# A Mamba-2 layer and a mixture of experts: where GpSimd waits, who subtracts chunk 3, and when squares, spread and raw loads come

### Which function is being tuned?

```python
x = x + layernorm(mamba2(layernorm(x)))      # in-projection, causal conv, scan in chunks, gated RMS norm, out-projection
h = layernorm(x)
probs = softmax(h @ router_w.T)              # 16 experts
top_vals, top_idx = top_k(probs, 4)
comb = zeros(N, 16); comb[n, top_idx] = top_vals / top_vals.sum(-1)
g = einsum('nh,ehi->eni', h, w_gate)         # 16 x 176 hidden columns
u = einsum('nh,ehi->eni', h, w_up)
y = einsum('eni,eih->enh', silu(g) * u, w_down)
routed = einsum('enh,ne->nh', y, comb)
shared = silu(h @ sh_gate) * (h @ sh_up) @ sh_down     # 704 hidden columns
x = x + layernorm(routed + sigmoid(h @ sh_gate_w) * shared)
```

### What was edited?

On GpSimd `skip(3)` goes ahead of `decay_c(2)`; after the low weights of chunk 0 it waits for the odd normalised quarter of the first half, then does `decay_c(3)` and the low weights of chunks 1 and 2. Chunk 3's low weights go to VectorE, between the statistics of the last two projected quarters. The last quarter's squares are no longer added up by GpSimd down to one tile: PE sums two tiles. PE does the last two sums of squares in the middle of step 2, no longer ahead of it. PE fills a gate bank of a shared step again once its silu has read it. The second logit rows, the spread of the first routed chunk, and the loads of raw chunk 9 and on, and VectorE's `hidden(2)`, change places.

```diff
@@
 EARLY = SHARED_CHUNKS
+DVE_LOW = 3
 SPLIT_AHEAD, SPLIT_ROUTED_AHEAD = 4, 3
 STEPS = [(c, half) for half in range(2) for c in range(SHARED_CHUNKS)] + [(c, None) for c in range(SHARED_CHUNKS, CHUNKS - 2)] + [(c, half) for half in range(2) for c in (CHUNKS - 2, CHUNKS - 1)]
@@
             return 16 * sum(spread_parts[i] for i in range(r % SPREAD_SLOTS, r + 1, SPREAD_SLOTS) if i)
+        def low_done(c):
+
+            if c == DVE_LOW:
+                return sem("w_lo_done_dve"), 1
+            return sem("w_lo_done"), c + (c < DVE_LOW)
+
         with nc.Block() as block:
             @block.sync
             def _(sp):
@@
                 def load_raw(c):
                     if c >= RAW_SLOTS:
-                        sp.wait_ge(sem("w_lo_done"), c - RAW_SLOTS + 1)
+                        sp.wait_ge(*low_done(c - RAW_SLOTS))
                     for dst_rows, src_rows, cols in raw_parts(c):
                         sp.dma_start(raw[c % RAW_SLOTS][dst_rows, cols], moe_w[c, src_rows, cols]).then_inc(sem(f"raw_loaded{c % RAW_SLOTS}"), 16)
@@
                     load_raw(c)
                 sp.wait_ge(sem("comb_t_done"), 1)
                 sp.dma_start(comb_dram, comb_t[:]).then_inc(sem("comb_stored"), 16)
+                load_raw(W_SLOTS + RAW_SLOTS)
                 sp.wait_ge(sem("comb_stored"), 16)
                 def load_spread(r):
@@
                         sp.dma_start(spread[r % SPREAD_SLOTS][rows, :], comb_dram[e:e + 1, :].to_broadcast(
                             [rows.stop - rows.start, SEQ])).then_inc(sem(f"spread_loaded{r % SPREAD_SLOTS}"), 16)
-                for r in range(1, SPREAD_SLOTS):
+                for r in range(1, ROUTED_CHUNKS):
                     load_spread(r)
-                for r in range(ROUTED_CHUNKS):
-                    if r >= SPREAD_SLOTS:
-                        load_spread(r)
                     if W_SLOTS + RAW_SLOTS + r < CHUNKS:
                         load_raw(W_SLOTS + RAW_SLOTS + r)
                 for q in range(QS):
@@
                     if q:
                         pool.wait_ge(sem("sq_sum_done"), q)
                     nc.gpsimd.tensor_tensor(sq_pair[:], ysq[q % 2][:, 0:2, :], ysq[q % 2][:, 2:4, :], ALU.add).then_inc(sem("sq_pair_done"), 1)
+                    if q == QS - 1:
+                        return
                     pool.wait_ge(sem("sq_pair_done"), q + 1)
                     if q >= 2:
@@
                 skip(2)
                 squares(0)
                 squares(1)
+                skip(3)
                 decay_c(2)
                 low_weights(0)
-                skip(3)
+                pool.wait_ge(sem("xn2_odd_done"), 1)
+                decay_c(3)
                 low_weights(1)
-                decay_c(3)
                 low_weights(2)
                 squares(2)
                 squares(3)
-                low_weights(3)
                 power_1()
                 low_weights(4)
                 power_2()
@@
                 squares(3)
                 for s in range(1, EARLY):
                     silu_gate(s)
+                    if s == EARLY - 1:
+                        route_rows(1)
                     hidden_high(s)
                     if s == EARLY - 4:
                         normalise()
                     if s == EARLY - 3:
                         route_rows(0)
                         high_x2(1)
-                route_rows(1)
                 for s in range(EARLY, len(STEPS)):
                     silu_gate(s)
                     if s == EARLY:
                         route_exps()
-                    if s == EARLY + 5:
+                    if s == FIRST_ROUTED:
                         spread_first()
                     hidden_high(s)
                     if s == EARLY + 3:
@@
                 def norm_quarter(i, j):
                     return nc.vector.scalar_tensor_tensor(xn2[:, j, :], x1[:, i * PAIR + j, :], mv2[:, j, 0:1], rs2[:, j:j + 1].to_broadcast([P, D_MODEL]), ALU.subtract, ALU.mult)
+
+                def low_weights_between():
+                    c = DVE_LOW
+                    dve.wait_ge(sem("w_hi_done"), c + 1)
+                    nc.vector.tensor_tensor(w_lo[slot_of(c)], raw[c % RAW_SLOTS], f32(w_hi[slot_of(c)]), ALU.subtract).then_inc(sem("w_lo_done_dve"), 1)
                 def low_x2(i):
                     dve.wait_ge(sem("x2_hi_done"), i + 1)
@@
                 hidden_low(0)
                 skip_path(3)
                 gate(3)
-                out_stats(1)
+                out_stats(1, low_weights_between)
                 hidden(1)
                 hidden_low(1)
                 residual(1)
+                hidden(2)
                 residual_stats(1)
-                hidden(2)
                 norm_stats(1)
                 hidden_low(2)
                 normalise(1)
@@
                 def sum_squares(q):
-                    pe.wait_ge(sem("sq_sum_done"), q + 1)
-                    nc.tensor.matmul(p_sq[q // PAIR][:, q % PAIR:q % PAIR + 1], sq_sum[q % 2][:], ones[:], start=True, stop=True, skip_group_check=True).then_inc(sem("sq_filled"), 1)
+                    dst = p_sq[q // PAIR][:, q % PAIR:q % PAIR + 1]
+                    if q < QS - 1:
+                        pe.wait_ge(sem("sq_sum_done"), q + 1)
+                        nc.tensor.matmul(dst, sq_sum[q % 2][:], ones[:], start=True, stop=True, skip_group_check=True).then_inc(sem("sq_filled"), 1)
+                        return
+                    pe.wait_ge(sem("sq_pair_done"), q + 1)
+                    nc.tensor.matmul(dst, sq_pair[:, 0, :], ones[:], start=True, stop=False, skip_group_check=True)
+                    nc.tensor.matmul(dst, sq_pair[:, 1, :], ones[:], start=False, stop=True, skip_group_check=True).then_inc(sem("sq_filled"), 1)
                 def turn_x2(i):
@@
                     c, half = STEPS[s]
                     b, cols = s % 2, columns(half)
                     hi, lo = w_hi[slot_of(c)], w_lo[slot_of(c)]
-                    pe.wait_ge(sem("w_lo_done"), c + 1)
+                    pe.wait_ge(*low_done(c))
                     def up_high_first():
@@
                     if s >= 2:
-                        pe.wait_ge(sem("h_lo_done" if is_half(s - 2) else "hidden_done"), s - 1)
+                        read = "h_lo_done" if is_half(s - 2) else "silu_g_done" if s - 2 < FIRST_ROUTED else "hidden_done"
+                        pe.wait_ge(sem(read), s - 1)
                     elif s == 1:
                         pe.wait_ge(sem("mix_done"), QS)
                     gate_or_up(p_g[b], G_OFF).then_inc(sem("g_filled"), 1)
@@
                 def rest_of_scan():
                     for q in range(PAIR, QS):
                         project_out(q)
+
+                def rest_of_squares():
                     for q in range(PAIR, QS):
                         sum_squares(q)
-                after_up = {1: rest_of_scan, EARLY + 2: lambda: mark(0), EARLY + 5: spread_first, FIRST_ROUTED: lambda: mark(1)}
+                after_up = {1: rest_of_scan, EARLY + 2: lambda: mark(0), FIRST_ROUTED: lambda: mark(1)}
                 def down_all(s):
                     half = STEPS[s][1]
                     down(s, range(QS) if half is None else range(half * PAIR, (half + 1) * PAIR)).then_inc(sem("down_done"), 1)
@@
                     down_all(EARLY - 2)
                     turn_logits()
-                amid_up = {1: lambda: scan_carried(QS - 1), EARLY: end_first_half, EARLY + 4: turn_comb}
+                amid_up = {1: lambda: scan_carried(QS - 1), 2: rest_of_squares, EARLY: end_first_half, EARLY + 4: turn_comb, FIRST_ROUTED: spread_first}
                 for s in range(LAST_WHOLE + 1):
                     if s == EARLY:
```

### Where does the old version spend its time?

How to read it: one execution, slowest core, us unless ns; L and a number is a source line. 1 busy time by engine, 2 the same in 40 slices (tenths; PEclk the granted TensorE clock), 3 DMA queues, 4 the chain that set the end, 5 groups by cost and what they waited for, 6 DMA issues and landing times.

```text
span 177.3 us, 2930 instructions; the slowest of 8 cores (175.1 to 177.3 us)
## 1 busy us (share of the span) xinstructions
PE 167.4 (94%) x1033; PEld 147.1 (83%) x1033; DVE 109.4 (62%) x242; ACT 92.4 (52%) x172; POOL 88.8 (50%) x84
## 2 busy tenths in 40 slices
PE   5999999996999999999999999999999999999990
PEld 4687877894999989988878888888888888889990
DVE  0579988878556669747266774455544444556674
ACT  3475999872752454484346544444444444443341
POOL 8389799579549500074164664444444444440022
PEclk9999999999699999999999999999999999999999
DMA  5871800003311430014857679785676689530003
GB/s 117 209 233 28 238 4 0 2 2 94 105 43 43 135 92 0 0 33 80 297 171 178 202 169 166 174 192 165 165 183 129 150 167 83 184 69 4 2 0 118
DMA packets 11215, 19.61 MB, mean 111 GB/s; under 512 B 1840, under 2 KB 4784, under 8 KB 11200
## 3 DMA queue, kind: packets, MB, share of 16 engines
q1 hardware_dynamic: 10768, 19.27, 44.6%
q10 hardware_dynamic: 432, 0.15, 0.4%
HBM read 18.86 MB, written 0.56 MB: 110 GB/s over the span
## 4 chain that ended last, share of the span: by engine, by line
PE 70%; DVE 10%; issue 6%; DMA 4%; ACT 3%; POOL 3%; SPq 2%; POOLq 0%; DVEq 0%; ACTq 0%
PE bank L1136 13%; PE bank L1138 12%; PE bank L1137 12%; PE bank L1445 5%; PE bank L1444 5%; PE bank L1443 5%; PE bank L1332 4%; PE bank L1150 4%; DMA win_raw<-in_moe 3%; PE bank L1292 2%; DVE bank L1042 2%; SPq L347 2%; DVE xn L926 1%; POOL win_lo L433 1%; PE bank L1178 1%
## 5 line engine op out<-in xcount | busy, mean ns | idle before, releaser
L433 POOL TENSOR_TENSOR w_lo<-win_raw,w_hi 128x768 fp32r<-128x768 f32 x15 | 27.9, 1858 | 33.3 <-ACT w_hi L591 33.3
L674 ACT ACTIVATE seg_hi<-bank 128x512 fp32r<-128x512 f32 (+2 forms) x36 | 18.1, 503 | 47.3 <-DVE bank L1042 47.3
L433 POOL TENSOR_TENSOR win_lo<-win_raw,win_hi 128x768 fp32r<-128x768 f32 (+1 forms) x13 | 23.5, 1805 | 24.7 <-ACT win_hi L591 23.9
L1055 DVE TENSOR_TENSOR seg_lo<-bank,seg_hi 128x512 fp32r<-128x512 f32 (+1 forms) x34 | 19.8, 581 | 17.3 <-ACT seg_hi L674 16.9
L1136 PE MATMUL bank<-xt_hi,win_hi 128*128 128x512 f32 (+1 forms) x80 | 29.0, 362 | 0.3 <-DVE bank L1042 0.3
L1039 DVE TENSOR_TENSOR weighted<-bank,spread 128x512 f32<-128x512 f32 (+1 forms) x24 | 15.5, 647 | 21.7 <-ACT bank L664 21.5
L1138 PE MATMUL bank<-xt_hi,win_lo 128*128 128x512 f32 (+1 forms) x80 | 28.4, 355 | 0.0
L1137 PE MATMUL bank<-xt_lo,win_hi 128*128 128x512 f32 (+1 forms) x80 | 28.3, 354 | 0.0
L1136 PE MATMUL bank<-xt_hi,w_hi 128*128 128x512 f32 (+1 forms) x74 | 26.4, 357 | 0.0
L1137 PE MATMUL bank<-xt_lo,w_hi 128*128 128x512 f32 (+1 forms) x74 | 25.9, 350 | 0.0
L1138 PE MATMUL bank<-xt_hi,w_lo 128*128 128x512 f32 (+1 forms) x74 | 25.8, 348 | 0.0
(11 more groups left out here) (212 smaller groups left out, 354.9 us busy)
## 6 DMA issues: line engine op xcount, KB each, us to landing
win_raw<-in_moe SPq DMA_DIRECT2D x27, 384.0 KB, 4.6
spread<-comb_scratch SPq DMA_DIRECT2D x7, 256.0 KB, 5.5
spread<-comb_scratch SPq DMA_DIRECT2D x4, 224.0 KB, 4.3
spread<-comb_scratch SPq DMA_DIRECT2D x4, 192.0 KB, 6.0
spread<-comb_scratch SPq DMA_DIRECT2D x4, 160.0 KB, 4.2
x_in<-in_x SPq DMA_DIRECT2D x2, 256.0 KB, 4.4
win_raw<-in_W_in SPq DMA_DIRECT2D x2, 256.0 KB, 6.7
win_raw<-in_W_in SPq DMA_DIRECT2D x1, 512.0 KB, 8.5
```

Source lines behind the costliest of these rows:

```text
L433: nc.gpsimd.tensor_tensor(w_lo[slot_of(c)][:, w_cols(c)], raw[c % RAW_SLOTS][:, w_cols(c)], f32(w_hi[slot_of(c)][:, w_cols(c)]), ALU.subtr ...
L674: nc.scalar.activation(h_hi[h_slot(s)][rows, cols], hidden_bank(s)[rows, cols], ACT.Copy).then_inc(sem("h_hi_done"), 1)
L1055: nc.vector.tensor_tensor(dst, hidden_bank(s)[rows, cols], f32(h_hi[h_slot(s)][rows, cols]), ALU.subtract).then_inc(sem("h_lo_done"), 1)
```

### What were the times without the change?

| what | value |
|---|---|
| profiled execution: its time / span of the slowest core (core 2) | 179.05 us / 177.3 us |
| busy PE / VectorE / ScalarE / GpSimd | 94% / 62% / 52% / 50% |
| span of cores 1, 2, 3, 7 | 177.0, 177.3, 177.1, 176.7 us |
| their granted clock in 44.0 to 47.5 us | 0.56, 0.52, 0.60, 0.67 |
| span of cores 0, 4, 5, 6 | 175.1, 175.6, 175.5, 175.4 us |
| their granted clock in 44.0 to 47.5 us | 1.00 each |
| PE busy in 66 to 78 us, core 2 | 11.68 of 12.00 us |
| second half's normalised quarters done (ScalarE) / PE starts their transposes | 60.61 us / 60.79 us |

### Did it help?

New time over old: 0.9849, so faster.

The kernel after takes 176.92 us (176.71 to 176.96), the kernel before 179.38 us (179.18 to 179.70) on the same chip: a ratio of 0.9849, 95% interval 0.9827 to 0.9871, or 2.46 us less. The forecast was 176.0 us, 3.5 us less.

What follows compares the result with a forecast made beforehand. The prediction took PE, busy 94% of the span, as the bound. Its terms, 1.45 + 1.7 + 0.6 + 0.3 - 0.5 = 3.5 us less, gave 176.0 us, 8 in 10 between 174.9 and 177.6.

Steps and rivals of the forecast that it cites:

- The quarter would take 0.48 us and PE's idle of 1.45 us would go.: Near 42 us, first half: with GpSimd waiting, VectorE's second normalised quarter takes 0.48 us; about 1.45 us off PE's path.
- The clock would stay up, for 1.7 us more.: Right behind PE's idle: without it no core's granted clock falls, so the slowest core gains about 1.7 us more.
- Two PE waits of 0.3 us each would go.: Logit rows ahead of the high part and the spread in mid-step remove PE waits of 0.3 and 0.3 us.
- The earlier chunk 9 may remove 0.3 us.: SyncE's loads: raw chunk 9, issued earlier, may remove another PE wait of 0.3 us.
- A new wait of 0.5 us at the second half's transposes.: Near 60.8 us: second half's normalisation comes later relative to PE, slack 0.2 us; a new wait of about 0.5 us.
- near 45.3 us: GpSimd's delayed low weights were to end near 45.3 us, before step 1 needs them.

### Why was the prediction right in its direction and 0.9 us too low?

The main cause of the 2.46 us is GpSimd's wait, with its new order around it. Without the wait a GpSimd subtraction from SBUF to SBUF shuts out VectorE's second normalised quarter (2.02 us instead of 0.48), PE idles 1.45 us, and behind the idle the clock falls on four of eight cores. With the wait alone the kernel took 177.99 us against 179.92; with all parts but the wait 179.24 against 179.92; with the wait and the earlier load of raw chunk 9 it took 177.64 against 180.63 on another chip, a ratio of 0.9851 (0.9787 to 0.9914) where the whole change has 0.9849.

Below, PE's way is the time from PE's first sums of squares, near 37 us, to ScalarE's last silu in the same trace. The forecast was added up from these steps:

- *The quarter would take 0.48 us and PE's idle of 1.45 us would go.* Right: the two quarters take 0.88 us, and PE starts step 0 of the feed-forward part 1.67 us earlier, counted from its first sums of squares on a core with a steady clock (8.53 to 6.86); a second idle of 0.17 us, for the first quarter, went too. The Trainium skill, SBUF — State Buffer, "Who interferes with whom", says that a VectorE operation with two SBUF inputs contends with a GpSimd operation that reads SBUF, and that the lock on the ports that they share is exclusive. The traces agree: before, the quarter ended 0.27 us behind GpSimd's subtraction, while VectorE's products with a PSUM operand kept their 0.69 us beside GpSimd.
- *The clock would stay up, for 1.7 us more.* Right in kind, and a little less in size. The clock fell to the lower of its two levels, 1.2 GHz, for most of 3.5 us on four cores before (mean 0.52 to 0.67), after 1.45 us of idle, and nowhere there in the kernel after. With the idle filled by six matmuls and nothing else changed, it stayed at 1.00 on all eight, and the time was 178.64 us against 179.92; the price of the fall was 1.4 to 1.6 us of way. The 1.7 was read from the spans, and those held some of the wait for raw chunk 9 too, which the forecast added once more. The Trainium skill, TensorE: Matmul & The Clock Gate, "What's actually happening", ties the gate to how busy PE has been recently. In this trace the same idle cost four cores and spared four; what decides between them stays open.
- *Two PE waits of 0.3 us each would go.* They went, and were worth nothing in the end. With the wait and the loads alone both were still there and PE's way was 128.56 to 128.59 us, against 128.59 to 128.60 with the whole change. In the whole change PE's way behind the second half's transposes is 0.44 us shorter than before (107.14 to 106.70 on core 6), and ahead of them 0.4 us is lost again. By the trace that loss goes to the squares in the middle of step 2, with two more matmuls, and a wait of about 0.15 us for hidden values; these were not taken out one by one. With all parts but the wait, PE's way was that of the kernel before to 0.05 us on the cores that kept their clock.
- *The earlier chunk 9 may remove 0.3 us.* Right in kind: it removed 0.5 us on the slowest core of before. It can be worth more: with the wait alone ScalarE stood up to 4.5 us for this load, PE up to 1.03 us, and the way of one core was 1.3 us longer. How late the load lands differs from core to core; with the idle only filled, so that PE was no earlier than before, four cores lost 0.3 to 1.0 us to it.
- *A new wait of 0.5 us at the second half's transposes.* This is the step that failed. There is no wait there, and 1.03 us is lost on the way to it: 0.40 to the lock itself, which moved; 0.40 to the squares and the hidden values, as above; 0.23 ahead of step 1, whose low weights end 8.4 us after PE's first sums of squares instead of 6.7. That is where the forecast had them (near 45.3 us), but not before step 1 needs them, as it said. The lock caught a VectorE product of 128x2 elements, the token offset, for 1.47 us instead of 0.15, since GpSimd's two delayed subtractions now run on to 47.46. With that product moved behind the last gate PE's way was 0.4 us shorter on every core. The forecast looked at what the delayed GpSimd work feeds, and not at what it runs beside.

In sum for a core with a steady clock: 1.67 - 0.23 - 0.80 + 0.44 = 1.08 us, where 1.45 + 0.6 - 0.5 = 1.55 was forecast; 1.07 was measured (129.67 to 128.60 on core 6). A core whose clock had fallen gains 2.55 to 2.95 us of way. On the slowest core of before that is 1.07 + 1.42 for the clock + 0.46 for chunk 9 = 2.95, of the 3.5 forecast. Outside the way the slowest core of after began 0.41 us later and ended 0.43 us longer, so that the spans of the two profiles differ by 2.1 us; the medians of the runs differ by 2.46.

### What carries over to other kernels?

When VectorE and GpSimd work at the same time, list the operations of VectorE that read two SBUF tiles, and look which GpSimd operation runs beside each. Moving one out of the way can put GpSimd beside another, and a tiny operation can pay nearly as much as a large one (1.47 us for 128x2 elements, 2.02 for 128x256). An idle of PE costs its length and, on some cores, as much again in clock (1.45 and 1.4 to 1.6 us here). And take a load order that is mostly hidden in the slower kernel as part of the change: here the late load of raw chunk 9 cost the slowest core 0.5 us of PE's way before, and 1.3 us with the wait alone.

### What was not expected?

- One idle of 1.45 us, the same on all cores, made the clock fall on four of eight. Which ones changed from one profile to the next (1, 2, 3, 7 in the kernel before; 0, 1, 2, 7 with all parts but the wait), so the slowest of eight cores pays nearly always.
- VectorE's low weights of chunk 3 (128x768) took 0.94 us on every core of the kernel after. With the token offset moved behind the last gate they took 1.31 to 1.48 us on four cores, on core 1 1.48, where GpSimd's pair sum of 0.72 us had started 0.06 us before them. It cost next to nothing: PE's way on those four is within 0.06 us of that of the others.
- The way from the first sums of squares to the last silu agrees between eight cores to 0.01 us in the kernel after, while their spans differ by 0.5 us.
